# Layer 0's projections moved into the front of a graph-network kernel

### What does this kernel compute?

```python
deg = maximum(segment_sum(ones, dst), 1); norm = deg ** -0.5
h = relu(layernorm(x))
x = x + relu(segment_sum((norm * (h @ w0))[src], dst) * norm + bias0)      # graph convolution
h = relu(layernorm(x)); y = h
for l in range(2):
    q, k, v = (y @ Wq[l].T + bq[l]) * scaling, y @ Wk[l].T, y @ Wv[l].T    # the projections
    p = edge_softmax(q[dst] . k[src])                                      # per head, over the edges of a node
    y = batchnorm(y + segment_sum(p * v[src], dst) @ Wo[l].T + bo[l])
    y = batchnorm(y + relu(y @ W1[l].T + b1[l]) @ W2[l].T + b2[l])
return x + layernorm(y)
```

### What does the change do?

Each tile's projections are made in the loop over the tiles, one tile behind: those of tile t-1 stand between the chunks of the sums of tile t on TensorE (Q after the third chunk, K after the fourth, V after the fifth), now 125 nodes wide. K and V go to device memory too (`k_heads`, `v_heads`), and layer 0's attention loads them by head. x is read a second time in a ring of four tiles. VectorE's work on the counts is cut into five pieces a tile; the mask is now made from ScalarE's relu(1 - count) times the large negative number, added to the log. Ahead of the loop, the one-hots come before the tallies, and the first five tallies are split (two, the needed groups, three). Cut diff:

```diff
-EARLY = 5
+EARLY = 2
+AHEAD = 5
...
-                for k in range(EARLY):
-                    tallies(k)
                 for q in range(QP):
...                                       # one-hots
+                for k in range(EARLY):
+                    tallies(k)
...                                       # needed groups
+                for k in range(EARLY, AHEAD):
+                    tallies(k)
...
-                for k in range(EARLY, NB):
+                for k in range(AHEAD, NB):
                     tallies(k)
...                                       # VectorE, loop over the tiles
+                merge(0)
+                for t in range(NT + 2):
+                    if t >= 2:
+                        low_v(t - 2)
+                    if t < NT:
+                        least(t)
+                    if 1 <= t <= NT:
+                        low_q(t - 1)
+                    if t < NT:
+                        mask(t)
+                    if t + 1 < NT:
+                        merge(t + 1)
+                    if 1 <= t <= NT:
+                        low_k(t - 1)
+                    if t < NT:
+                        convolve(t)
...                                       # ScalarE
+                for t in range(NT + 2):
+                    if t < NT:
+                        chunk(t, 0)
+                        chunk(t, 1)
+                    if t >= 2:
+                        high_v(t - 2)
+                    if 1 <= t <= NT:
+                        normalise(t - 1)
+                    if t < NT:
+                        chunk(t, 2)
+                        logarithm(t)
+                    if 1 <= t <= NT:
+                        keep_turned(t - 1)
+                    if t < NT:
+                        chunk(t, 3)
+                    if 1 <= t <= NT:
+                        high_q(t - 1)
+                    if t < NT:
+                        chunk(t, 4)
+                        absent(t)
+                    if 1 <= t <= NT:
+                        high_k(t - 1)
...                                       # TensorE
+                def project(t, name, ps, summed, read, count):
+                    nodes = slice(t * P, (t + 1) * P)
...
+                    for o in range(FC):
+                        for k in range(FC):
+                            mm = pe.matmul(ps[:, o * P:(o + 1) * P], lhsT=weights[name][:, k, o * 128:(o + 1) * 128],
+                                           rhs=xt[:, k, nodes], start=(k == 0), stop=(k == FC - 1))
...
+                for t in range(NT + 1):
+                    if t < NT:
+                        turn(t, 0)
+                        turn(t, 1)
+                        add(t, 0)
+                        turn(t, 2)
+                        add(t, 1)
+                    if t >= 1:
+                        turn_x1(t - 1)
+                    if t < NT:
+                        turn(t, 3)
+                        add(t, 2)
+                    if t >= 1:
+                        pe.wait_ge(xt_ready, t)
+                        project(t - 1, "wq_sb", q_ps, q_summed, q_scaled, FC)
+                    if t < NT:
+                        turn(t, 4)
+                        add(t, 3)
+                    if t >= 1:
+                        project(t - 1, "wk_sb", k_ps, k_summed, k_low, 1)
+                    if t < NT:
+                        add(t, 4)
+                    if t >= 1:
+                        project_v(t - 1)
...                                       # transformer
-            projections(nc, named, psum_of, sb_of, g, layer)
-            weights.close()
+            if layer > 0:
+                projections(nc, named, psum_of, sb_of, g, layer)
+                weights.close()
...                                       # attention, SyncE's queue
+                def load_head(h):
+                    sp.dma_start(keys[:, h, :], g["k_heads"][h * 128:(h + 1) * 128, :]).then_inc(heads_loaded[h // 2], 16)
+                    load_rows(sp, values[:, h, :, :].rearrange("p t e -> p (t e)"), g["v_heads"][h * P:(h + 1) * P, :], heads_loaded[h // 2])
...
-                for t in range(2):
-                    load_queries(t)
-                    for c in range(NKC):
-                        load_mask(t, c)
+                load_queries(0)
+                for c in range(NKC):
+                    if layer == 0 and c < 2:
+                        load_head(c)
+                    load_mask(0, c)
+                if layer == 0:
+                    for h in range(2, H):
+                        load_head(h)
+                load_queries(1)
+                for c in range(NKC):
+                    load_mask(1, c)
```

More of the change, by code:

```diff
@@ L205, in front @@
         with ExitStack() as first:
+            x_sb = sb(first, "x_sb", [P, NT, D])
             w0_sb = sb(first, "w0_sb", [128, FC, D])
@@ L242, in front @@
             cnt = [sb(second, f"cnt{b}", [P, N]) for b in range(2)]
-            logc = sb(second, "logc", [P, N])
             bias = [sb(second, f"edge_bias{b}", [P, N]) for b in range(2)]
-        deg_ps = psum(ctx, "deg_ps", [HI, LO])
-        needed_ps = psum(ctx, "needed_ps", [NT, 2 * 128])
+            xr = [sb(second, f"x_ring{r}", [P, D]) for r in range(XR)]
+            weights = dict(wq=g["wq"], wk=g["wk"], wv=g["wv"])
+            projection_weights(sb, second, weights)
+            bq8 = sb(second, "bq8", [128, FC])
+            qf = sb(second, "qf", [128, FC, P])
+            q_both = [sb(second, f"q_both{b}", [128, FC, 2, P], F16) for b in range(2)]
+            k_hi = [sb(second, f"k_hi{b}", [128, FC, P], F16) for b in range(2)]
+            k_lo = [sb(second, f"k_lo{b}", [128, FC, P], F16) for b in range(2)]
+            v_both = [sb(second, f"v_both{b}", [P, H, 2 * DH], F16) for b in range(2)]
+        with ExitStack() as first:
+            deg_ps = psum(first, "deg_ps", [HI, LO])
+            needed_ps = psum(first, "needed_ps", [NT, 2 * 128])
+        q_ps = psum(ctx, "q_ps", [128, BANK])
+        k_ps = psum(ctx, "k_ps", [128, BANK])
+        v_ps = psum(ctx, "v_ps", [P, BANK])
         turn_ps = [psum(ctx, f"turn_ps{b}", [128, BANK]) for b in range(2)]
@@ L292, in front @@
         cnt_t_used = sem("cnt_t_used")
+        x_back = [sem(f"x_back{r}") for r in range(XR)]
         x1_ready = sem("x1_ready")
-        x1_stored = sem("x1_stored")
+        x1_stored = [sem(f"x1_stored{r}") for r in range(XR)]
+        vec_loaded = sem("vec0_loaded")
+        weights_loaded = sem("weights0_loaded")
+        bq_ready = sem("bq0_ready")
+        q_summed, k_summed, v_summed = sem("q0_summed"), sem("k0_summed"), sem("v0_summed")
+        q_scaled = sem("q0_scaled")
+        q_high, k_high, v_high = sem("q0_high"), sem("k0_high"), sem("v0_high")
+        q_low, k_low, v_low = sem("q0_low"), sem("k0_low"), sem("v0_low")
+        qkv_stored = [sem("qkv0_stored0"), sem("qkv0_stored1")]
+        QKV = 6 * 16 + BOTH
         x1_var = sem("x1_var")
@@ L317, in _, with load_x, store_bias @@
                 sp.dma_start(bias0_sb[:, :], bias0.broadcast_to([P, D])).then_inc(bias0_loaded, 16)
+                sp.dma_start(vec[:, :], g["vectors"][0:128, :]).then_inc(vec_loaded, 16)
                 sp.wait_ge(needed_ready, 3)
                 sp.wait_ge(first_done, 1)
-                def stores(t):
-                    sp.wait_ge(bias_ready, t + 1)
+                def load_x(t):
+                    load_rows(sp, xr[t % XR][:, :], x[t * P:(t + 1) * P, :], x_back[t % XR])
+                def store_bias(t):
+                    sp.wait_ge(bias_ready, NKC * (t + 1))
@@ L324, in stores @@
                     store_rows(sp, bias_rows[t * P:(t + 1) * P, :], bias[t % 2][:, :], bias_stored[t % 2])
[L325 to L337, removed]
@@ L338, in _, with store_x1, store_q @@
-                stores(NT - 1)
+                def store_x1(t):
+                    sp.wait_ge(x1_ready, t + 1)
+                    store_rows(sp, x1_rows[:, t * D:(t + 1) * D], xr[t % XR][:, :], x1_stored[t % XR])
+                def store_q(t):
+                    b = t % 2
+                    sp.wait_ge(q_low, t + 1)
+                    for odd in range(2):
+                        sp.dma_start(q_tiles[t * DH:(t + 1) * DH, :].rearrange("d (c o x) -> d o c x", o=2, c=FC)[:, odd, :, :],
+                                     q_both[b][64 * odd:64 * odd + 64, :, :, :].rearrange("p c s n -> p c (s n)")
+                                     ).then_inc(qkv_stored[b], 16)
@@ new lines, in store_k, with store_v @@
+                def store_k(t):
+                    b = t % 2
+                    sp.wait_ge(k_low, t + 1)
+                    for part, tile in ((0, k_hi[b]), (1, k_lo[b])):
+                        for odd in range(2):
+                            rows_of = k_heads[:, t * P:(t + 1) * P].rearrange("(c o s d) n -> o s d c n", c=FC, o=2, s=2)
+                            sp.dma_start(rows_of[odd, part, :, :, :], tile[64 * odd:64 * odd + 64, :, :]).then_inc(qkv_stored[b], 16)
```

(137 more changed lines are left out.)

64 lines of the change are left out of this document (23 added, 41 removed).

### Where does the old version spend its time?

One profiled execution on the slowest core, in us unless ns is written; L12 is line 12 of the kernel. 1 busy time (PEld: TensorE's weight loads), 2 busy tenths in 40 slices (PEclk: granted clock), 3 DMA queues, 4 the chain that ended last, 5 costly groups with the idle time before them and its releaser, 6 DMA issues. The chain is left out here.

```text
span 3619.5 us, 70328 instructions
## 1 busy us (share of the span) xinstructions
PE 3049.1 (84%) x24162; PEld 2377.0 (66%) x24162; DVE 2364.8 (65%) x6711; ACT 1898.4 (52%) x3816; POOL 2244.9 (62%) x1979
## 2 busy tenths in 40 slices
PE   1460997556699899999999998998999999999986
PEld 1220453223377688888888887676888888888875
DVE  6898553232111788888888885224788888888856
ACT  0120443222122677777777771124787777777734
POOL 2888888888100677777777770003777777777734
PEclk9995998777799999999999999999999999999997
DMA  9444563443322999999999981226999999999961
GB/s 369 63 82 96 117 144 57 77 81 62 99 46 57 172 165 165 163 167 168 163 163 165 167 148 52 46 46 134 166 167 167 161 160 168 167 161 168 156 134 57
DMA packets 1255283, 476.66 MB, mean 132 GB/s; under 512 B 1203970, under 2 KB 1229595, under 8 KB 1246114
## 3 DMA queue, kind: packets, MB, share of 16 engines
q1 hardware_dynamic: 1114028, 440.24, 62.2%
q0 software_dynamic: 133120, 0.80, 3.7%
q10 hardware_dynamic: 7788, 31.21, 2.5%
HBM read 138.70 MB, written 70.75 MB: 58 GB/s over the span
## 5 line engine op out<-in xcount | busy, mean ns | idle before, releaser
L1189 DVE CUSTOM_DVE_ANT_0 prob<-s_ps,mask 125x500 f32<-125x500 f32 x1600 | 1058.6, 673 | 278.5 <-PE s_ps L1036 215.7
L971 POOL TENSOR_TENSOR staged<-prob,staged 125x500 f16<-125x500 f32 x960 | 1066.4, 1117 | 165.4 <-ACT staged L965 104.6
L1126 ACT ACTIVATE prob<-prob,neg_max 125x1000 f32<-125x1000 f32 (+1 forms) x960 | 954.8, 995 | 118.8 <-DVE scrap L1195 117.9
L1036 PE MATMUL s_ps<-keys,queries 128*125 128x500 f16 x3200 | 945.0, 377 | 30.4 <-DVE chunk_max L1189 15.7
L371 POOL DMA_INDIRECT counts<-count,cell x320 | 743.4, 2323 | 167.1 <-issue 95.7
L1067 PEld LDWEIGHTS o_ps<-values,across 125*125 125x125 f16 x7680 | 590.1, 138 | 205.0 <-issue 56.1
L1067 PE MATMUL o_ps<-values,across 125*125 125x128 f16 x7680 | 606.2, 222 | 40.8 <-DMA across<-staged 40.1
L965 POOL CAST staged<-prob 125x500 f16<-125x500 f32 x640 | 386.4, 604 | 377.5 <-ACT prob L1126 229.9
L1202 DVE TENSOR_TENSOR p_lo<-t_ps,p_hi 125x500 f16<-125x500 f32 x640 | 431.9, 675 | 90.9 <-ACT p_hi L1136 90.4
L1047 PE MATMUL t_ps<-identity,prob 125*125 125x125 f32 x2560 | 412.8, 284 | 9.2 <-ACT agg L1146 9.0
L1136 ACT CAST p_hi<-t_ps 125x500 f16<-125x500 f32 x640 | 361.8, 565 | 91.7 <-PE t_ps L1047 91.0
(11 more groups left out here) (139 smaller groups left out, 3709.7 us busy)
## 6 DMA issues: line engine op xcount, KB each, us to landing
mask<-bias_rows SPq DMA_DIRECT2D x200, 218.8 KB
counts<-xt ACTq DMA_DIRECT2D x8, 3054.0 KB, 38.2
parts<-counts SPq DMA_DIRECT2D x20, 1093.8 KB
bias_rows<-edge_bias SPq DMA_DIRECT2D x20, 1093.8 KB
queries<-q_tiles SPq DMA_DIRECT2D x80, 250.0 KB, 4.4
pair_row<-pair_flat SPq DMA_DIRECT2D x40, 437.5 KB
across<-staged SPq DMA_TRANSPOSE x960, 3.3
q_tiles<-q_both SPq DMA_DIRECT2D x80, 125.0 KB, 3.0
```

What stands on the lines that cost most here:

```text
L971: engine.tensor_tensor(here[0:P, BPC:2 * BPC, 0:P], prob[u % PROBS][:, k * KC:(k + 1) * KC].rearrange("p (s c) -> p s c", s=BPC), here[0:P ...
L1036: mm = pe.matmul(s_ps[n % SB][:, 0:KC], lhsT=queries[b][:, h, part, :], rhs=keys[:, h, c * KC:(c + 1) * KC], start=(part == 0), stop=(part ...
L1126: act.activation(here, here, ACT.Exp, bias=neg_max[u % 4][:, :], accum_out=sums[u // H % 2][:, u % H, piece:piece + 1]).then_inc(exped, 1)
L1189: dve.tensor_tensor_reduce(out=prob[u % PROBS][:, at], in0=s_ps[n % SB][:, 0:KC], in1=bias[b][:, at], scale=1.0, scalar=MASKED, op0=ALU.ad ...
```

### How long did it take before?

| What | us |
|---|---|
| median of three runs | 3626.06 |
| profiled execution, its own time | 3621.36 |
| its span in the trace | 3619.5 |
| TensorE busy, 370 to 500 us of the span | 128.17 of 130 |
| TensorE busy, 700 to 840 | 80.82 of 140 |
| TensorE busy, 1060 to 1160 (projections) | 100.00 of 100 |
| GpSimd busy, 700 to 840 | 122.93 of 140 |

### Did it help?

Change in run time: -4.6%.

The kernel takes 3463.09 us (median of four runs, 3459.94 to 3465.55) against 3627.94 us before (four runs). The ratio is 0.9539, with a 95% interval of 0.9515 to 0.9562: 165 us faster.

The account below looks back on a forecast made before the run. TensorE, with projections filling its waits for counts, was to set the front's end: attention's first load at 1035 us against 1178, 143 us gained, less likely 28 us given back loading keys and values, giving 3,511 us (3,475 to 3,560).

Parts of the forecast that it names:

- the sum for the front: Before attention: 20 tiles from 340 us at 32.9 us each, plus last projection, stalls and last stores: 1035 us against 1178.
- That the backlog of counts never vanishes and TensorE sets the end: Tile loop: a tile at 32.9 us stays under GpSimd's 41.9 us, but the initial backlog stays, so TensorE sets the end.
- A tile at 32.9 us plus 1 us of stalls: TensorE's tile loop: 20.4 us of sums plus 12.5 us of projections per tile, with stalls of 1 us a tile added.
- The 20 us allowed for stalls: TensorE's tile loop: stalls at 1 us a tile over 20 tiles, added to the front's time.
- The last projection: End of the front: one more projection added after 20 tiles that each already held 12.5 us of projections.
- The sums at 340 us: Start of TensorE's sums: one-hots first cover VectorE's 24.4 us wait for pair rows, so sums begin at about 340 us.
- 28 us given back by loading K and V: Layer 0's attention: 10 MB of keys and values loaded ahead of the first transposes cost 15 to 35 us, likely 28.
- 24 issues of 0.6 us: Loads of keys and values from memory: 24 more issues of about 0.6 us each, ahead of attention's first transposes.
- The slower outcome: VectorE-ScalarE chain to projections stalls TensorE some 10 us a tile, and attention starves for heads: about 3,640 us; chance 0.03.

### Why was the prediction right on the cause and wrong on the size?

The main cause of the 165 us: the front's TensorE waited for counts that GpSimd delivers slowly, and the projections, until then a stage of their own of about 208 us (970.06 to 1178.12) on a fully busy TensorE, now stand in those waits. From the first sum to attention's first load TensorE's idle time fell from 181.8 to 15.1 us, and that stretch by 183.7 us. With the projections put behind all sums again, and nothing else undone, the kernel took 3588.5 us instead of 3463.1; with VectorE's work on the counts also back in one instruction each instead of five, 3639.6 us, no faster than before the change (3627.9 us when the change was measured).

The forecast was 3,511 us: 143 us gained ahead of attention, with its first load at 1035 us, and 28 us given back in it. Measured were 187.0 us gained, with the first load at 991.2 us, and 36.6 us given back. The steps that failed are terms of the sum for the front: a tile's cost and stalls above all.

- **That the backlog of counts never vanishes and TensorE sets the end: right.** It was argued from a tile's cost against GpSimd's pace. With the last indirect DMA 48 us later (914.3 us instead of 866.0, by VectorE's work in long instructions) the kernel took 3466.4 us, the same; with the sums starting 8.9 us earlier, attention's first load came 7.7 us earlier. The Trainium skill, Perfetto Trace Analysis, section Optimization Strategy, says that where the most-contended engine changes between regimes of a kernel, interleaving the regimes may help; this trace agrees, with 166.7 us of idle time filled.
- **A tile at 32.9 us plus 1 us of stalls: too high, the first step that failed.** It measured 30.91 us. The sum held that 125 columns cost more per column than wider products, and priced a record of 128x125 in FP32 at 0.14 us, the busy time of attention's output products divided by their number. Those come eight at a time, in 1.11 us. In the projections 32 follow each other in 3.73 us. One record by itself shows 0.28 us and each that follows adds (3.73 - 1.11) / 24 = 0.11 us, so short groups look dearer per record than long ones. In the run with the projections behind all sums, those of one tile follow those of the tile before after 10.58 us, not the 12.5 us counted. Before the change 250 nodes took 20.36 us (1012.44 to 1032.80), or 10.18 us for 125, so the narrow products cost only 4% more. The misprice is about 37 us over 19 tiles. The 20 us allowed for stalls, for which the sum gave no reason, did not occur: between two tiles TensorE idles 0.32 us. Attention's eight records in the trace before, and what follows them:

```profile
1262.95 1.11 PE L1089 MATMUL t_ps<-agg,wo_sb 128*128 128x125 f32 x8
1263.89 0.60 PE L1047 MATMUL t_ps<-identity,prob 125*125 125x125 f32 x4
```

- **The last projection was counted twice.** The sum had 20 tiles with 20 projections and then added "the last projection" again, though the first tile has none: 12.5 us.
- **The sums at 340 us: they began at 359.5, the second step that failed.** The sum took nearly the whole wait of 24.4 us for pair rows off the old start, 362.8 us. With the one-hots first, VectorE's last tally did end earlier, but only by 9.2 us (340.1 instead of 349.3): 21.6 us of the wait were covered, and 12.0 us came back as a wait for x. Then the load of the first counts took that back: VectorE's wait for it grew from 9.0 to 18.6 us, as 3 MB of weights and rows of x now stand ahead of it in the queue. From the first merge to the first turn it was 0.8 us instead of 4.5, so that the sums began 3.3 us earlier in all. With the counts first the wait was 9.0 us again and the kernel took 3447.9 us. With the one-hots put back behind the tallies the kernel took 3471.8 us, 8.7 us more.
- **The front's sum together.** 1035 us was forecast for attention's first load. The later start adds 19.5 us, and the cheaper tiles, the stalls and the double count take away 69.5 us; the 6 us that remain to the measured 991.2 us fall to what follows the last sums, which took longer than counted. So the front gained 44 us more than forecast. By luck the start that was put too early hid part of the error in the other terms.
- **28 us given back by loading K and V: right in kind, 9 us short.** It measured 36.6 us in layer 0's attention. With six of the eight heads not loaded, 34.8 us came back, and the kernel took 3424.2 us. The wait stands where the sum put it, at the first transposes, which are behind all heads in one queue: TensorE waits 28.6 us for one of them. But the sum's 24 issues of 0.6 us are only 14.4 us, and the bytes weigh more: 7.7 MB at the 238 GB/s at which the DMA engines then ran are, as an estimate, 32 us.
- **Left over.** From layer 0's feed-forward to the end of layer 1's, the trace after is 8.9 us shorter than that of before (1362.5 against 1371.4 us). Kernels with the same code in this stretch took 1353.1 to 1362.5 us, so a part may be due to the new order of V in the core's memory, but no run isolates it. The final norm is 3.4 us longer. The two profiled executions differ by 155.8 us, the medians by 164.9; the 9 us between lie within the spread of the kernel before (3621.4 to 3640.1 us).

The slower outcome needed a chain through VectorE and ScalarE that stalls TensorE 10 us a tile, and an attention that starves for its heads. The first did not happen: x1 of the last tile is turned 7.0 us after its sums end, which bounds the chain up to there, and in the loop the one-tile lag gives it 12.0 us of other TensorE work (408.39 to 420.39 us). The second did, to the 36.6 us above.

### What carries over to other kernels?

When a stage on a starved engine is followed by a stage that keeps the same engine full, compute what a merged step costs against the pace of the producer. If it is below that pace but there is a backlog at the start, the engine itself can set the end, and then the start of the stretch and the cost of a step are what to measure; here counts that were complete 48 us earlier were then worth 3 us. Price a matrix product by the spacing of records in a long group, not by a short group's average, and follow a new start through to the load that it waits for.

### What did the runs show of the hardware that was not expected?

Long VectorE instructions slow GpSimd's indirect DMAs. Between 360 and 940 us the mean of one was 2307 ns before the change, 2065 ns with VectorE's work in pieces of 500 columns, and 2283 ns with the change but instructions of 2500 columns again; the longest of the whole run was 2456 ns in the changed kernel and 4537 ns with the long instructions. VectorE's busy time from the first sum to attention's first load was no smaller with the pieces (247.9 us against 224.1 with the long instructions), so it is not the amount of work. In the timeline of the kernel before, the indirect DMAs that lie beside long VectorE instructions are the slow ones:

```profile
505.33 1.99 POOL L371 DMA_INDIRECT counts<-count,cell  x1 [0.30 <-issue]
507.62 3.17 POOL L371 DMA_INDIRECT counts<-count,cell  x1 [0.30 <-issue]
511.09 3.77 POOL L371 DMA_INDIRECT counts<-count,cell  x1 [0.30 <-issue]
...
507.50 1.43 DVE L510 TENSOR_SCALAR edge_bias<-cnt 125x2500 f32<-125x2500 f32 x1
510.24 2.76 DVE L513 SCALAR_TENSOR_TENSOR edge_bias<-edge_bias,logc 125x2500 f32<-125x2500 f32 x1 [1.31 <-ACT logc L581]
```

The Trainium skill, SBUF — State Buffer, section SBUF: two separate sides, says that VectorE, in an instruction in a 2-port mode or with two inputs from SBUF (the latter only against a GpSimd instruction that reads SBUF), and GpSimd share a pair of ports as an exclusive lock, which whichever starts first holds for its whole instruction. This trace agrees in that the delay follows what is left of VectorE's instruction when the DMA starts: 1.2 us over the usual 1.99 us where 1.3 us are left, and 1.8 us where 1.9 us are left. That it is this lock no run here isolates. With the projections behind the sums the pieces were worth 51 us of the kernel's time; between them, 3 us.

The granted clock followed the work: 0.78 of full speed from 700 to 840 us, where TensorE was busy for 58% of the time, and 1.00 when the same stretch was 99% busy. The sums themselves also took less time: 362.0 us of busy time for their 800 records instead of 378.2, and 370.3 us with the projections behind all sums. The granted clock of the stretch from the first sum to attention's first load was 0.99, 0.88 and 0.91 in these three kernels.
